# Attention in a transformer block: values and ones of two key tiles in one visit, with four key tiles of exponentials kept

**Trace summary.** The page is one execution under the profiler, slowest core; times in us unless marked ns, Lnnn a source line. Parts: engine busy times, 40 slices in busy tenths (PEclk is TensorE's granted clock), DMA queues, the critical chain, the costliest instruction groups (busy, mean ns, idle before and its releaser), DMA issues. The chain is left out here.

```text
span 1428.3 us, 18494 instructions
## 1 busy us (share of the span) xinstructions
PE 1317.6 (92%) x6640; PEld 793.6 (56%) x6640; DVE 751.6 (53%) x1365; ACT 519.3 (36%) x898; POOL 237.9 (17%) x217
## 2 busy tenths in 40 slices
PE   4989999999999999999958884999999999999996
PEld 2765545444545454454326663666666666667774
DVE  6528555565655565556137885322242324233898
ACT  2521444554544455455522222222222222222341
POOL 1131000000000000000003666000000000003774
PEclk8996999999999999999977885999999999999998
DMA  6523222222222222221126521976587648664851
GB/s 242 207 63 82 57 54 56 65 63 66 68 68 69 62 67 61 61 61 46 31 78 218 201 74 38 350 286 258 183 338 267 270 162 342 226 273 179 271 172 67
DMA packets 79810, 207.13 MB, mean 145 GB/s; under 512 B 22859, under 2 KB 31691, under 8 KB 74866
## 3 DMA queue, kind: packets, MB, share of 16 engines
q1 hardware_dynamic: 69106, 196.59, 41.3%
q0 software_dynamic: 10624, 9.50, 2.2%
HBM read 164.56 MB, written 41.16 MB: 144 GB/s over the span
## 5 line engine op out<-in xcount | busy, mean ns | idle before, releaser
L780 DVE TENSOR_REDUCE mx<-ps_s 128x1 f32<-128x512 f32 x512 | 317.3, 684 | 128.0 <-PE ps_s L656 127.9
L757 ACT ACTIVATE probs<-ps_t 128x512 f32<-128x512 f32 x512 | 268.0, 601 | 205.5 <-PE ps_t L674 205.0
L656 PE MATMUL ps_s<-stack 96*128 96x512 f32 x512 | 220.2, 452 | 5.2 <-issue 3.7
L674 PE MATMUL ps_t<-stack 98*128 98x512 f32 x512 | 206.4, 414 | 3.3 <-ACT probs L757 3.3
L656 PEld LDWEIGHTS ps_s<-stack 96*128 96x128 f32 x512 | 97.9, 196 | 102.4 <-DVE mx L780 62.4
L685 PE MATMUL ps_o<-probs,v_all 128*32 128x512 f32 x1024 | 136.3, 604 | 0.0
L1697 DVE TENSOR_TENSOR ws_l<-ws_raw,ws_h 128x1536 fp32r<-128x1536 f32 x44 | 77.2, 1757 | 111.8 <-ACT ws_h L1642 111.8
L674 PEld LDWEIGHTS ps_t<-stack 98*128 98x128 f32 x512 | 96.3, 190 | 70.0 <-issue 36.9
L691 PE MATMUL ps_o<-probs,ones_col 128*32 128x512 f32 x1024 | 133.3, 592 | 0.0
L1580 PE MATMUL ps_acc<-ws_h,wp_h 128*128 128x512 f32 x352 | 121.8, 407 | 4.0 <-DVE wp_h L1762 4.0
L619 POOL TENSOR_TENSOR cnorm<-o_sb,rsum 128x512 f32<-128x512 f32 x15 | 19.3, 1283 | 396.1 <-DMA rsum<-inv_d 396.1
(11 more groups left out here) (190 smaller groups left out, 1862.8 us busy)
## 6 DMA issues: line engine op xcount, KB each, us to landing
e_gu<-in_wgu SPq DMA_DIRECT2D x16, 2816.0 KB, 9.5
ws_raw<-in_wsh SPq DMA_DIRECT2D x44, 768.0 KB, 7.6
stack<-part SPq DMA_DIRECT2D x184, 128.0 KB, 2.4
e_da<-in_wd_a SPq DMA_DIRECT2D x16, 1024.0 KB, 5.6
e_db<-in_wd_b SPq DMA_DIRECT2D x16, 384.0 KB, 6.2
x_sb<-in_x SPq DMA_DIRECT2D x16, 256.0 KB, 4.6
wm<-in_wmod SPq DMA_DIRECT2D x4, 1024.0 KB, 6.8
xe_d<-zero SPq DMA_DIRECT2D x16, 256.0 KB, 8.6
```

The costliest lines, as they stand in the source:

```text
L656: eng.matmul(bank(what), stack[0:STACK, u % SLOTS3, hd, qt * P:(qt + 1) * P], stack[0:STACK, u % SLOTS3, 2 + hd, cc * HALF:(cc + 1) * HALF ...
L674: eng.matmul(ps_t[tile % BANKS][:], stack[:, u % SLOTS3, 2 + hd, kt * P:(kt + 1) * P], stack[:, u % SLOTS3, hd, cc * HALF:(cc + 1) * HALF] ...
L757: eng.activation(probs[:, (QT * u + kt) % RING, hd, cc * HALF:(cc + 1) * HALF], ps_t[tile % BANKS][:], ACT.Exp, scale=SCALE).then_inc(s_ex, 1)
L780: eng.tensor_reduce(mx[:, u % 2, at, cc:cc + 1], bank(("S", u, m)), AX.X, ALU.max)\
```

**Old kernel.**

| what | value |
|---|---|
| time, median of 3 | 1426.08 us |
| profiled execution, its own time | 1430.07 us |
| its span | 1428.3 us |
| TensorE (PE) busy | 1317.6 us, 92% |
| weight loads (PEld) | 793.6 us, 56% |
| VectorE (DVE) busy | 751.6 us, 53% |
| ScalarE (ACT) busy | 519.3 us, 36% |
| 400 to 500 us, within the attention: PE, DVE, ACT busy | 99.79, 59.07, 49.69 us; clock 1.00 |
| 512 row maxima on VectorE | 317.3 us, 684 ns each |
| 512 exponentials on ScalarE | 268.0 us, 601 ns each |
| products with values, with ones | 136.3 us and 133.3 us |

**Task.**

```python
# B, S, D = 2, 1024, 512; 16 heads of 32; all float32
h = layernorm(x) * (1 + ca) + sa
mixed = h @ Wqkv.T                       # q, k, v of each head
attn = einsum('gqd,gkd->gqk', q, k) * norm
attn = softmax(attn, axis=-1)            # 32 (batch, head) pairs of 1024 x 1024
ctx = einsum('gqk,gkd->gqd', attn, v)
x = x + ga * (ctx @ Wproj.T + bproj)
h = layernorm(x) * (1 + cb) + sb
x = x + gb * moe_ffn(h)                  # 32 experts, top 4, and a shared one
```

**Modification.**

`probs` gets a fourth slot. TensorE no longer issues `weighted` once for each key tile: it issues it at even kt alone, there for the two key tiles before, one after the other. The waits inside `weighted` and on ScalarE are the same expressions as before.

```diff
-    RING = 3
+    RING = 4
...
                     if kt in PROJ_AT and u + 3 < PAIRS:
                         proj(u + 3, PROJ_AT.index(kt))
-                    if kt >= 1:
+                    if kt >= 2 and kt % 2 == 0:
+                        weighted(u, kt - 2)
                         weighted(u, kt - 1)
-                    elif u >= 1:
+                    elif kt == 0 and u >= 1:
+                        weighted(u - 1, QT - 2)
                         weighted(u - 1, QT - 1)
                     for w, m in post:
                         score(w, m)
                     if kt == ROW_AT and u + 1 < PAIRS:
                         max_rows(u + 1)
+            weighted(PAIRS - 1, QT - 2)
             weighted(PAIRS - 1, QT - 1)
```

**Predicted.** TensorE was taken to set the pace, busy 99.8 of every 100 us in the attention. Per unit +0.8 +0.3 +0.75 - 1.14 = +0.7 us, over 14 units +10 us: 1436 us, range 1421 to 1447.

**After the run.** Slower: a run takes 1.3% more time than it did.

The changed kernel takes 1444.83 us, median of 4 runs (1443.45 to 1445.62), against 1425.97 us (4 runs, 1425.48 to 1426.88): ratio 1.013, 95% interval 1.0113 to 1.0148, that is 16 to 21 us slower. The executions that were profiled took 1443.45 us (span 1441.6) and 1430.07 us (span 1428.3), so the two traces show 13.3 us of it. Runs of one kernel differ by some us: in the later experiments the kernel before had medians of 1428.67 and 1429.93 us, and each experiment is compared with the runs made beside it.

What follows compares the result with a forecast made beforehand.

Steps and rivals of the forecast that it cites:

- What the pairs save: TensorE's entries and exits between scores and products: about 0.28 us each, 64 of the 128 go, 18 us gained.
- The ten scores behind kt 0: Ten scores instead of six await three banks emptied at 0.616 us each: stretch about 5.6 us, +0.8 us a unit.
- The stretches with seven scores: The two stretches with seven scores between visits: some 0.3 us more lost together in a unit.
- The projection's bank: At kt 7 no visit hides the low part; the third score behind waits 0.65 to 0.85 us, +0.75 in the sum.
- The last units: The last two units, short of scores: gains and losses about cancel, so nothing was added for them.
- The way to the other side: Counter-case: VectorE, 41% free, catches up; half the losses vanish, the 18 us stand, about 1420 us; chance of faster 0.22.

**Why the prediction was right on the direction and short on the size.**

The prediction said slower, 1436 us; the kernel takes 1444.83 us, 18.9 us more than before where 10 were forecast.

**The cause.** A visit is the sixteen products of one key tile with values and ones; the change puts two of them back to back, as a pair, four pairs in a unit. A pair saves one coming and going of TensorE between scores and products. It costs where a visit of before had stood between TensorE and something that was not ready: a score bank that VectorE had still to empty, or the maxima on their way to the next unit. In a middle unit the traces give 1.36 us saved and 2.1 us lost: 0.75 us in the ten scores behind kt 0, 0.3 us in the two stretches with seven scores, and 1.03 us behind the projection at kt 7. The last two units lose another 5.5 us. Of 15.1 us in the attention, the 12 middle units are thus 8.8 us and the end is 5.5 us.

The missing visit at kt 7 is the largest of these: the change moved it to the next kt 0, into a pair. With that pair alone taken apart in every unit, and the three others kept, the kernel takes 1430.1 us beside 1428.67 us of the kernel before (ratio 0.9998 to 1.0022). That visit had covered two things: the emptying of the projection's bank (a unit is 0.68 us shorter with it) and the load of the maxima in the last units (5 us there).

VectorE's pace is the other part. With the row maxima taken over half of the columns, so that VectorE needs 0.41 instead of 0.61 us for a bank, the changed kernel takes 1409.79 us and the kernel before 1408.8 us. That does not mean that every wait had been one for the maxima: in these two traces the ten scores wait no more, but the projection's bank, which ScalarE's copy and VectorE's subtraction must free, still costs some 0.8 us a unit and the last unit 3.3 us, and the savings of the pairs pay for most of it.

**What the pairs save: right in kind, a little small.** The prediction took 0.28 us for one entry and exit. The layout of a unit gives 0.34 us: 0.14 us inside the visits (3.57 against 2 x 1.86 us) and 0.1 us each on the last score ahead and the first matmul behind. Four of them are 1.36 us a unit instead of 1.14. The section Key Properties of the page TensorEngine Tiling (Array Packing) of the Trainium skill says that a change of tiling mode drains TensorE; these products use 32 columns and the scores 128, and the trace agrees as far as the change costs time, 0.34 us for coming and going together; a drain itself is not seen in it.

**The ten scores behind kt 0: right.** Forecast were 5.6 us for the stretch, measured 5.54. That VectorE has 41 us of 100 free did not help, because its free time lies in the visit, where no more than three banks can be waiting. With half maxima the stretch took 4.41 us, the time of its matmuls. With the pair behind the ten scores alone taken apart, so that a visit at kt 1 parts them again, a unit became 0.41 us shorter. The stretches with seven scores cost 0.3 us more, as forecast: 0.11 and 0.2 us, once the 0.2 us of entry and exit saved in each is added back.

**The projection's bank: right in kind, undersized.** Forecast were 0.65 to 0.85 us, of which the sum took 0.75. The stretch grew from 6.89 to 7.72 us, and 0.2 us of entry and exit had been saved in it, so that the cost is 1.03 us. The third score behind the projection starts 0.87 us after its neighbour instead of 0.235: this is the wait that was forecast. What was left out is the queue behind it, for the next two scores come 0.60 us apart instead of 0.47, each waiting for VectorE; with half maxima some 0.8 of the 1.03 us were left. Since entries and exits were undersized by 0.22 us and this by 0.28, a unit came out at +0.73 us for a forecast of +0.7. That the total of a unit is right to 0.03 us is luck, since the two errors cancel; the terms were right to 0.3 us.

**The last units: the term that failed.** The prediction put them at nothing, as savings and losses of the last two units would about cancel where scores are short. From the second to last transpose of the maxima to the end of the sums they cost 5.5 us, more than half of the 10 us that the whole sum came to. What it overlooked is a path that has nothing to do with the score banks: the maxima of a unit go from their transpose over a copy to a load of the stack, and its first `scores_t` needs them. Ahead of each of the last two units stands no projection at kt 7, and there the visit alone had covered this path. Without it TensorE stood still for 1.0 and 1.31 us. In the last unit the granted clock also fell, to 0.70 and 0.59 in stretches of 4 us. Eight products with ones, 0.86 us from start to start at full clock, then took 1.69 us, so this is the step from 2.4 to 1.2 GHz. Part 1 of TensorE: Matmul & The Clock Gate in the Trainium skill names the same two levels and ties the lower one to an engine that was not busy; the trace has the same two levels, and TensorE had waited 1.31 us ahead of the first fall and 0.75 us ahead of the second. With a visit put back ahead of the last unit alone, the last unit took 35.98 instead of 38.60 us.

**The way to the other side did not come.** The prediction's counter-case was that VectorE catches up and half of the losses vanish (1420 us). With the real maxima it does not catch up within a stretch. Even at 0.41 us a bank the changed kernel was not the faster one, because the wait for the copy and the subtraction and the one for the maxima's load stayed.

**Left open.** The two traces show 15.1 us in the attention and 13.3 us in all, the medians 18.9 us (16 to 21 by the interval); runs of the kernel before alone lie between 1425.4 and 1434.9 us, so the last few us can't be given to a site. Why the clock fell in one kernel and not in another is open too (below).

**What to carry to other kernels.**

Work that does not need a shared set of banks is cover for those who empty them. Before such work is drawn together to save entries and exits, look at each place where it stood: count the bank users that now follow each other, times the pace of the engine that empties them, and find the slow chains (a projection's two-step copy, a load that feeds the next unit) that it had hidden. In this kernel the pairs gained only with the emptying engine faster than TensorE (0.41 us a bank against 0.47 us for a score and its `scores_t`), and then 0.14 us a unit; a free share of 41% on that engine was no sign of it. Go through the last units by themselves, because what covers a wait in the middle may be missing there.

**What the runs showed of the hardware that was not expected.**

The clock of TensorE depended on more than the wait ahead. In the last unit of the changed kernel it fell after a wait of 1.31 us, and again after one of 0.75 us for ScalarE. With the pair behind kt 0 taken apart the wait of 1.32 us was there too, and the one of 0.74 us, but the clock fell only once, behind the first. With the visit put back ahead of the last unit alone no long wait was left, yet behind a wait of 0.74 us for ScalarE the clock was 0.64 between 708 and 712 us. With the pair at kt 0 taken apart everywhere, a wait of 0.74 us for ScalarE came in the last unit too, as it does in the kernel before, and in both the clock stayed at 1.00 throughout (34.53 us with that pair taken apart, 34.13 us before). No run here tells what made the difference.
